# Packed edge lists for the two convolutions, and constant products between the real ones

## The diff under test

The lists are packed: the 106,250 edges stand one behind the other in 831 tiles, whatever block they are of, and a convolution gathers 831 tiles in place of 880. A tile that holds the edges of two blocks is multiplied once for each, so there are 831 + 48 = 879 steps; a table row gives each step's block and another its ring slot. The key of an edge is now its whole destination, and the one-hot matrix compares it with the lane plus 128 times the block. In the first convolution ScalarE copies each step's key column into its place (one register load and one 128x1 copy per step); the second uses the same copies. The ring has 64 slots; SyncE counts the landed tiles in their order, and VectorE waits for them ahead of the one-hot matrix. TensorE loads the slot into a register, and behind each real product come three products of a constant (128x128 identity by 128x512 of zeros, half precision), written into a PSUM bank that nothing reads. The table rows are made at the start of the stage before the first convolution.

```diff
 
 
 CUT_A = cut(2, 4)
-CUT_B = cut(1, 22)
+TB = -(-EDGES // P)
+UB = 22
+SB = TB + NB - 1
+CUT_B = Cut(1, 1, SB, TB, TB + 2, UB, SB // UB)
+RB = 64
 HB = 64
 MB = HB + NB
...
     ch.link(v.tensor_single_scalar(r.blk_i[:], key[:], 7, ALU.arith_shift_right))
-    ch.link(v.tensor_copy(r.blk[:], r.blk_i[:]))
+    if size.K > 1:
+        ch.link(v.tensor_copy(r.blk[:], r.blk_i[:]))
+    else:
...
-    ch.link(v.tensor_scalar(r.sup_i[0:MB, :], r.cum[0:MB, EW:EW + 1], float(size.K - 1), None, ALU.add))
-    ch.link(v.tensor_single_scalar(r.sup_i[0:MB, :], r.sup_i[0:MB, :], size.K.bit_length() - 1, ALU.arith_shift_right))
-    v.tensor_copy(r.sups[0:MB, :], r.sup_i[0:MB, :]).then_inc(r.s_sups, 1)
+    if size.K > 1:
+        ch.link(v.tensor_scalar(r.sup_i[0:MB, :], r.cum[0:MB, EW:EW + 1], float(size.K - 1), None, ALU.add))
+        ch.link(v.tensor_single_scalar(r.sup_i[0:MB, :], r.sup_i[0:MB, :], size.K.bit_length() - 1, ALU.arith_shift_right))
+        v.tensor_copy(r.sups[0:MB, :], r.sup_i[0:MB, :]).then_inc(r.s_sups, 1)
+    else:
+        v.tensor_copy(r.sups[0:MB, :], r.cum[0:MB, EW:EW + 1]).then_inc(r.s_sups, 1)
     dve.wait_ge(r.s_base, nth + 1)
     ch.link(v.tensor_scalar(r.base[0:MB, :], r.ps_base, float(size.K), None, ALU.mult))
     ch.link(v.tensor_scalar(r.first[0:MB, :], r.cum[0:MB, 0:EW], r.base[0:MB, 0:1], None, ALU.add))
     ch.step(v.tensor_single_scalar(r.first[0:HB, :], r.first[0:HB, :], BIT, ALU.arith_shift_right))
     ch.link(v.tensor_single_scalar(r.first[HB:MB, :], r.first[HB:MB, :], (1 << BIT) - 1, ALU.bitwise_and))
     v.tensor_copy(r.parts[0:MB, :], r.first[0:MB, :]).then_inc(r.s_first, 1)
-    ch.link(v.tensor_tensor(r.cum_lane[0:HB, :], r.ps_base[0:HB, :], r.sups[0:HB, :], ALU.add))
+    if size.K > 1:
+        ch.link(v.tensor_tensor(r.cum_lane[0:HB, :], r.ps_base[0:HB, :], r.sups[0:HB, :], ALU.add))
+    else:
+        ch.link(v.tensor_tensor(r.sup_i[0:HB, :], r.ps_base[0:HB, :], r.cum[0:HB, EW:EW + 1], ALU.add))
+        ch.link(v.tensor_single_scalar(r.sup_i[0:HB, :], r.sup_i[0:HB, :], P.bit_length() - 1, ALU.arith_shift_right))
+        ch.link(v.tensor_copy(r.cum_lane[0:HB, :], r.sup_i[0:HB, :]))
+        ch.link(v.scalar_tensor_tensor(r.cum_lane[0:HB, :], r.cum_lane[0:HB, :], 1.0, r.lane[0:HB, :], ALU.add, ALU.add))
     v.tensor_scalar(r.ends[0:HB, :], r.sup[0:HB, 0:CUT_B.NSUP], r.cum_lane[0:HB, 0:1], None, ALU.is_ge).then_inc(r.s_ends, 1)
     for c in range(CHUNKS):
...
+def gather_tiles(pool, table, rows, records, s_pass, s_rows, s_out):
+
+    for t in range(TB):
+        s = t % RB
+        if t >= RB:
+
+            pool.wait_ge(s_out, t - RB + NB)
+            pool.sem_inc(s_pass, 1)
+        pool.indirect_dma_start(
+            out=rows[:, s * D:(s + 1) * D], out_offset=None, in_=table,
+            in_offset=bass.IndirectOffsetOnAxis(ap=records[:, t, 0:1], axis=0)).then_inc(s_rows[s], 16)
+
+
...
+def step_tables(nc, dve, ch, m, tmp):
+
+    v = nc.vector
+    count, block = tmp
+    one = m.ones_f[0:1, 0:1].to_broadcast([1, SB])
+    ch.step(v.tensor_tensor_scan(count[:], one, one, 0.0, ALU.mult, ALU.add))
+    ch.step(v.tensor_scalar(m.first_of[:], m.lane_row[:, 0:NB], float(P), None, ALU.mult))
+    ch.link(v.tensor_copy(block[:], m.etab_b[:]))
+    ch.step(v.tensor_scalar(m.etab_b[:], block[:], -1.0, float(NB - 1), ALU.mult, ALU.add))
+    ch.link(v.tensor_tensor(count[:], count[:], block[:], ALU.subtract))
+    ch.link(v.tensor_scalar_min(count[:], count[:], float(TB)))
+    ch.link(v.tensor_scalar(m.tile_b[:], count[:], -1.0, None, ALU.add))
+    ch.link(v.tensor_single_scalar(m.slot_b[:], m.tile_b[:], RB - 1, ALU.bitwise_and))
+    ch.link(v.tensor_single_scalar(m.slot_b[:], m.slot_b[:], D.bit_length() - 1, ALU.logical_shift_left))
+
+
+STEP_LINKS = 9
+
...
+def convolution(nc, m, stage, table, expand):
 
     with ExitStack() as stack:
         cx = Ctx(nc, stack, stage, Arena(m.big, m.free, BIG))
-        G, K, NSUP, NT, _, UN, STEPS = CUT_B
-        rows = [cx.sb(f"rows{s}", [P, G, D]) for s in range(UN)]
-        key = cx.sb("key", [P, NT])
-        onehot = [cx.sb(f"onehot{p}", [P, G, P]) for p in range(2)]
+        rows = cx.sb("rows", [P, RB * D])
+        key = cx.sb("key", [P, TB])
+        onehot = [cx.sb(f"onehot{p}", [P, P]) for p in range(2)]
         ps_o = [cx.pb(f"ps_o{p}", [P, D]) for p in range(2)]
+        ps_idle = cx.pb("ps_idle", [P, 512])
+        still = cx.sb("still", [P, 512], BF16)
+        FILL = 3
+        s_still = cx.sem("still")
         s_pass = cx.sem("pass")
-        s_rows = [cx.sem(f"rows_in{s}") for s in range(UN)]
-        s_used = [cx.sem(f"rows_used{s}") for s in range(UN)]
-        s_key = cx.sem("key")
-        s_hot = cx.sem("hot")
-        s_acc = cx.sem("acc")
+        s_rows = [cx.sem(f"rows_in{s}") for s in range(RB)]
+        s_tiles = cx.sem("tiles")
+        s_key, s_local = cx.sem("key"), cx.sem("local")
+        s_hot, s_out, s_acc = cx.sem("hot"), cx.sem("out"), cx.sem("acc")
         block = stack.enter_context(nc.Block())
+        ROUNDS = SB // UB
+        REST = SB - ROUNDS * UB
 
         @block.gpsimd
         def _(pool):
-            gather_rows(pool, CUT_B, table, rows, m.records, s_pass, s_rows, s_used)
+            gather_tiles(pool, table, rows, m.records, s_pass, s_rows, s_out)
+
+        @block.sync
+        def _(sp):
+            sp.sem_inc(s_tiles, NB - 1)
+            with sp.Fori(0, TB // RB) as i:
+                for s in range(RB):
+                    sp.wait_ge(s_rows[s], (i + 1) * 16)
+                    sp.sem_inc(s_tiles, 1)
+            for s in range(TB % RB):
+                sp.wait_ge(s_rows[s], (TB // RB + 1) * 16)
+                sp.sem_inc(s_tiles, 1)
 
         @block.tensor
         def _(pe):
-            with pe.Fori(0, STEPS) as i:
-                for s in range(UN):
-                    u, p = i * UN + s, s % 2
-                    pe.wait_ge(s_rows[s], (i + 1) * (16 * G))
-                    pe.wait_ge(s_hot, u + 1)
-                    pe.wait_ge(s_acc, i * UN + max(s - 1, 0))
-                    for j in range(G):
-                        ins = nc.tensor.matmul(ps_o[p][:], onehot[p][:, j, :], rows[s][:, j, :],
-                                               start=j == 0, stop=j == G - 1)
-                    ins.then_inc(s_used[s], 1)
+            def step(u, p):
+
+                slot = pe.value_load(m.slot_b[0:1, bass.ds(u, 1)], min_val=0, max_val=(RB - 1) * D)
+                pe.wait_ge(s_hot, u + 1)
+                wait(pe, s_acc, u - 1)
+                nc.tensor.matmul(ps_o[p][:], onehot[p][:], rows[:, bass.ds(slot, D)], start=True, stop=True).then_inc(s_out, 1)
+                for _ in range(FILL):
+                    nc.tensor.matmul(ps_idle[:], m.ident_h[:], still[:], start=True, stop=True)
+
+            pe.wait_ge(s_still, 1)
+            for u in range(UB):
+                step(u, u % 2)
+            with pe.Fori(1, ROUNDS) as i:
+                for s in range(UB):
+                    step(i * UB + s, s % 2)
+            for u in range(ROUNDS * UB, SB):
+                step(u, u % 2)
+
+        if expand:
+            @block.scalar
+            def _(act):
+                act.wait_ge(s_key, 1)
+
+                def local(u):
+
+                    t = act.value_load(m.tile_b[0:1, bass.ds(u, 1)], min_val=0, max_val=TB - 1)
+                    nc.scalar.activation(m.local[:, bass.ds(u, 1)], key[:, bass.ds(t, 1)], ACT.Copy).then_inc(s_local, 1)
+
+                with act.Fori(0, ROUNDS) as i:
+                    for s in range(UB):
+                        local(i * UB + s)
+                for u in range(ROUNDS * UB, SB):
+                    local(u)
 
         @block.vector
         def _(dve):
             v = nc.vector
-            v.tensor_copy(key[:], m.records[:, 0:NT, 1]).then_inc(s_key, 1)
-            dve.wait_ge(s_key, 1)
-
-            def hot(u, s):
-                v.tensor_scalar(onehot[s % 2][:, 0, :], m.lane_row[:], key[:, bass.ds(u, 1)], None, ALU.is_equal)\
-                    .then_inc(s_hot, 1)
-
-            def add(u, s, used):
-
-                b = dve.value_load(m.etab_b[0:1, bass.ds(u, 1)], min_val=0, max_val=NB - 1)
-                dve.wait_ge(s_used[s], used)
+            if expand:
+                v.tensor_copy(key[:], m.records[:, 0:TB, 1]).then_inc(s_key, 1)
+
+            v.memset(still[:], 0.0).then_inc(s_still, 1)
+
+            def block_of(u):
+                return dve.value_load(m.block_b[0:1, bass.ds(u, 1)], min_val=0, max_val=NB - 1)
+
+            def hot(u, p, b):
+
+                if expand:
+                    dve.wait_ge(s_local, u + 1)
+                dve.wait_ge(s_tiles, b + (u + 1))
+                v.tensor_scalar(onehot[p][:], m.lane_row[:], m.first_of[:, bass.ds(b, 1)], m.local[:, bass.ds(u, 1)],
+                                ALU.add, ALU.is_equal).then_inc(s_hot, 1)
+
+            def add(u, p, b):
+
+                dve.wait_ge(s_out, u + 1)
                 wait(dve, s_acc, u)
```

(64 more changed lines are left out.)

## What the kernel has to compute

```python
def _gcn_conv(x, edge_index, W, b, num_nodes):
    ...
    loop = jnp.arange(num_nodes, dtype=src.dtype)
    src = jnp.concatenate([src, loop])
    dst = jnp.concatenate([dst, loop])
    deg = jax.ops.segment_sum(jnp.ones_like(dst, dtype=x.dtype), dst, num_segments=num_nodes)
    dis = jnp.where(deg > 0, jax.lax.rsqrt(jnp.maximum(deg, 1.0)), 0.0)
    norm = dis[src] * dis[dst]
    h = x @ W
    msg = h[src] * norm[:, None]
    out = jax.ops.segment_sum(msg, dst, num_segments=num_nodes)
    return out + b
...
z = _gcn_conv(x, edge_index, W1, b1, n)
z = _gcn_conv(z, edge_index, W2, b2, n)
z = jnp.where(z >= 0, z, prelu_a[None, :] * z)
```

## Where the time went without the edit

| | before |
|---|---|
| time, median of 3 runs | 6161.37 us (6158.58 to 6168.01) |
| the profiled execution, its own time | 6161.16 us |
| its span | 6159.4 us |
| mean granted clock of TensorE | 0.794 |
| TensorE (PE) busy | 4893.6 us (79%) |
| VectorE (DVE) busy | 3106.6 us (50%) |
| ScalarE (ACT) busy | 1767.9 us (29%) |
| GpSimd (POOL) busy | 4100.8 us (67%) |

### One profiled run, no edit

One profiled execution on the slowest core, in us unless ns is written; L12 is line 12 of the kernel. 1 busy time (PEld: TensorE's weight loads), 2 busy tenths in 40 slices (PEclk: granted clock), 3 DMA queues, 4 the chain that ended last, 5 costly groups with the idle time before them and its releaser, 6 DMA issues. The chain is left out here.

```text
span 6159.4 us, 106941 instructions
## 1 busy us (share of the span) xinstructions
PE 4893.6 (79%) x22999; PEld 3373.0 (55%) x23000; DVE 3106.6 (50%) x9154; ACT 1767.9 (29%) x4052; POOL 4100.8 (67%) x4266
## 2 busy tenths in 40 slices
PE   5589978888887659999947887777688877773799
PEld 3433357777776649999933333333233333333798
DVE  7677755555554651111155555555455555547344
ACT  0037745555554225555520000000100000000454
POOL 5777767777776577777766777777577777752111
PEclk8889989999999559999976666666566666655899
DMA  6100034444447331111153333333533333344210
GB/s 204 45 1 1 1 86 108 108 108 107 107 108 91 135 102 45 38 37 37 35 173 98 105 105 105 105 105 105 115 105 105 105 105 105 105 82 155 71 35 25
DMA packets 302607, 541.21 MB, mean 88 GB/s; under 512 B 97036, under 2 KB 201706, under 8 KB 301841
## 3 DMA queue, kind: packets, MB, share of 16 engines
q0 software_dynamic: 184336, 395.71, 25.1%
q1 hardware_dynamic: 102880, 130.25, 6.4%
q10 hardware_dynamic: 15264, 13.90, 0.6%
HBM read 443.44 MB, written 97.84 MB: 88 GB/s over the span
## 5 line engine op out<-in xcount | busy, mean ns | idle before, releaser
L851 PE MATMUL conv_ps_o<-all_big 128*128 128x256 f32 x3520 | 1764.7, 613 | 508.1 <-DMA all_big<-table,all_big 269.4
L523 POOL DMA_INDIRECT all_big<-table,all_big x1760 | 1667.6, 947 | 608.5 <-issue 535.6
L851 PEld LDWEIGHTS conv_ps_o<-all_big 128*128 128x128 f32 x3520 | 789.0, 275 | 1483.5 <-DVE all_big L862 1124.6
L871 DVE TENSOR_TENSOR all_big<-all_big,conv_ps_o 128x256 f32 x1760 | 740.9, 421 | 1090.7 <-PE conv_ps_o L851 999.6
L538 POOL DMA_INDIRECT all_big<-table,all_big x928 | 884.7, 953 | 323.4 <-issue 252.7
L197 POOL DMA_INDIRECT list_b<-first_place_b x831 | 808.4, 973 | 318.6 <-issue 261.2
L670 ACT ACTIVATE all_big<-all_big 128x128 f32<-128x128 bf16 x928 | 493.9, 602 | 323.8 <-PE att_ps_o L624 323.4
L197 POOL DMA_INDIRECT list_a<-all_big x425 | 421.4, 991 | 179.8 <-issue 133.4
L862 DVE TENSOR_SCALAR all_big<-all_lane_row,all_big 128x128 f32<-128x128 f32 x1760 | 529.8, 301 | 15.0 <-issue 14.9
L624 PE MATMUL att_ps_o<-all_big 128*128 128x257 f32 x1856 | 482.7, 406 | 29.2 <-DVE all_big L785 27.8
L785 DVE SCALAR_TENSOR_TENSOR all_big<-all_big,att_ps_o 128x257 f32 x464 | 224.2, 483 | 374.9 <-ACT all_big L686 143.6
(11 more groups left out here) (356 smaller groups left out, 6315.4 us busy)
## 6 DMA issues: line engine op xcount, KB each, us to landing
all_big<-table,all_big POOLq DMA_INDIRECT x2688, 2.8
slots<-all_big SPq DMA_DIRECT2D x1, 13568.0 KB
ea_x<-slots SPq DMA_DIRECT2D x106, 128.0 KB
results<-ea_y ACTq DMA_DIRECT2D x106, 128.0 KB
list_b<-first_place_b POOLq DMA_INDIRECT x831, 2.1
table<-all_big SPq DMA_DIRECT2D x50, 256.0 KB
all_big<-in_e0w SPq DMA_DIRECT2D x1, 8192.0 KB
all_big<-in_e0w SPq DMA_DIRECT2D x2, 4096.0 KB, 16.9
```

What stands on the lines that cost most here:

```text
L523: pool.indirect_dma_start(out=rows[s][:, j, :], out_offset=None, in_=table, in_offset=bass.IndirectOffsetOnAxis(ap=records[:, u * G + j, 0 ...
L851: ins = nc.tensor.matmul(ps_o[p][:], onehot[p][:, j, :], rows[s][:, j, :], start=j == 0, stop=j == G - 1)
L871: v.tensor_tensor(acc, acc, ps_o[s % 2][:], ALU.add).then_inc(s_acc, 1)
```

## Measured

Run time went up by 0.77%.

The changed kernel takes 6208.06 us (median of 4 runs, 6206.76 to 6217.39), the kernel before beside it 6163.3 us: a ratio of 1.0077, interval 1.0065 to 1.009. It is some 45 us slower (6208.06 - 6163.3), where 6075 us was forecast.

The account below looks back on a forecast made before the run. TensorE was taken to bound both convolutions at 1.20 us per step, a gain of 46 us each, 92 us; some ten small operations beforehand add 6 us: 6161 - 92 + 6 = 6075 us, range 6035 to 6175.

Parts of the forecast that it names:

- the gathers on GpSimd set the pace before: Both convolutions, old kernel: each gather takes 0.95 us busy plus 0.30 us issue, 80 or 81 in 100 us whatever the clock.
- packing pays 123 us: Both convolutions: 49 fewer gathers each, 49 x 2 x 1.25 us = 123 us, if a step takes at most 1.18 us.
- VectorE's 1.1 to 1.2 us per step: Convolution step on VectorE: one-hot 0.30, add 0.42 and register load about 0.45 us, together 1.1 to 1.2 us.
- the 1055 us of the forecast: Each convolution after the change: 879 steps x 1.20 us = 1,055 us against 1,101, a gain of 46 us.
- TensorE at 1.22 us a step: Convolution step on TensorE: constant products 0.70 plus real pair 0.52 = 1.22 us, taken as 1.20 for overlap with weight loads.
- Its price of 0.23 us for a constant product: TensorE: a half-precision product of 512 columns costs 0.23 us (380.7 us / 1624), read from a stretch at clock 0.98.
- A clock near full: TensorE in the convolutions: the three constant products keep it busy, lifting the granted clock from 0.61 to 0.71 to near full.
- it brings nothing back: Convolutions: the half-speed clock cost little before, as GpSimd set the pace, so a fuller clock returns nothing more.
- ScalarE under 0.75 us: First convolution only, per step: one register load of 0.45 us and one tiny copy under 0.30, so under 0.75 us.
- The 6 us for the step tables: Before the first convolution: some ten small operations over an 879-element row on one partition add about 6 us.
- The way named for a slower result: TensorE's unhidden ring-slot register load adds some 0.1 us: 1.32 us a step, 6285 us in all; slower had chance 0.18.

## Looking back

### Why the prediction was wrong

The prediction said 6075 us, faster; 6208 us were measured, 45 us slower than the kernel before. The main cause is VectorE: its own instructions make a step of 1.25 us in the first convolution and 1.22 in the second, and each turn of its loop of 22 steps takes 1.14 us more, where the packed lists could pay only with steps of 1.18 us on average, turns included. With every second register load of a block number on VectorE left out (some steps then add the sums of the wrong block) and all else as in the change, the kernel took 6010 us against 6155 for the kernel before: the whole gain of packing, and more, was there as soon as VectorE was quick enough.

Two steps of the prediction failed: it took TensorE for the slowest engine of a step and put VectorE too low, and it had no term for the turns of the loop. Point by point:

- That the gathers on GpSimd set the pace before, 1.25 us each, whatever the clock, was right. The old lists with the constant products ran at a full clock and took 0.9994 of the time before.
- That packing pays 123 us if a step takes at most 1.18 us was right as a condition. With half the register loads a convolution took 1043 us for 831 gathers, against 1119 and 1117 us before.
- VectorE's 1.1 to 1.2 us per step is the term that was mis-sized. It was put together from 0.30 for the one-hot matrix, 0.42 for the add and 0.45 for the register load. Measured: 0.34 us from the start of the add to that of the next one-hot matrix, 0.34 for the one-hot matrix itself, now with two operands indexed by registers, and 0.57 of register load and the waits behind it: 1.25 us. The new step also has more register arithmetic and one wait more in the second convolution (for the landed tile), two in the first (also for ScalarE's copy); that would fit 1.22 against 1.25 us, but no run separates them. Above 1.18 by 0.07, over 879 steps that is 61 us of the first convolution.
- The sum had no term for the turns of the loop. Before, they were covered: the old steps could go at 1.07 us and caught up between turns, as the gathers came only every 1.25. After, VectorE had no slack, so each turn went straight into the time. With 87 turns instead of 39 in each convolution the kernel took 6320 us, 0.96 us per added turn in the first convolution and 1.31 in the second, 1.14 on average. So 39 turns of the change are 37 and 51 us, and 61 + 37 = 98 of the 109 us between the 1152 us of the first convolution and the 1043 us that the gathers allow; for the second it is 35 + 51 = 86 of 89 us. Against the 1055 us of the forecast the two took 97 and 77 us more: 44 and 18 by the longer steps (0.05 and 0.02 x 879), 37 and 51 by the turns. The rest was not taken apart.
- The forecast put TensorE at 1.22 us a step, by its overlaps at 1.20, and took that as the pace. It was the wrong bound, and too high: with half the register loads left out one real product followed the other after 1.10 us, three constant ones between. A sum of busy times counts their overlaps twice. Its price of 0.23 us for a constant product was said to come from a stretch at a clock of 0.98; the products behind it, half of them of 416 columns and not 512, ran between 390 and 793 us and none in that stretch. The constant products taken out of the change made it 0.35% slower, not faster.
- A clock near full was right (1.00 in both windows), and for the old lists so was that it brings nothing back. With packed lists the constant products are worth 0.35%. Without them the clock was 0.53, a usual step still took 1.25 us, and the one step of a round that has no register load ahead of its add took 0.93 us instead of 0.63 in a round that was read, and 0.92 and 0.78 on average in the two convolutions: 39 x (0.29 + 0.15) = 17 us, the whole of the difference.
- ScalarE under 0.75 us was right: one copy every 0.73 us. The 6 us for the step tables, for which the prediction named no source, were not to be seen: between the start of the last product of the first experts' first layer and the first gather of the convolutions lie 180.6 us before and 179.0 us after.
- The way named for a slower result, a register load of TensorE that isn't hidden, was not what happened: the 1.10 us per step had that load in it. It was the right kind of cost on the wrong engine; that the kernel did come out slower does not speak for it.

What stays open is how the 0.57 us divides between the register load, the arithmetic on registers and the waits, and why it is 0.57 where the add before had 0.45; only the whole was measured, and that it goes where the load goes.

### What to carry to other kernels

Once a pacing engine gets less to do, every other engine's circle has to be priced in full: from start to start in the timeline, with register loads, waits and loop turns, and not busy times or one cheap example of a load. A cost that is covered by slack today (here 1.14 us per loop turn, 39 turns in each convolution) comes due as soon as the slack is spent. Unrolling helped here only as long as the body wasn't loaded anew: 10, 22 and 44 steps a round took 6320, 6208 and 6314 us.

### What the runs showed of the hardware

- A loop body of 44 steps instead of 22 made VectorE's turn 4.27 us long instead of 1.72, with 2.39 MB instead of 0.76 on a queue that carries instructions. The Trainium skill, "Runtime: NRT & Kernel Launch", section "Instruction fetch mechanics", adds that this is one reason to prefer full unrolling; the runs show the opposite for a half-way step, as 44 was slower than 22. A full unrolling wasn't tried.
- Most of the turn is not the branch. The Trainium skill, "Advanced Engine Details and Errata", section "Control Flow Timing", gives about 108 ns for a compare-and-branch. The trace has 1.72 us of idle time at a turn with two register loads, and 0.57 us at a step with one; twice 0.57 leaves, as an estimate, 0.58 us for branch, counter and waits. In the second convolution the same gap was 1.44 us where the loop was entered and 1.23 us where it was left, both without a jump back, so that by estimate some 0.3 to 0.5 of the usual 1.70 us go with the jump back (behind the loop the places in the table are fixed numbers, which saves register arithmetic too):

```profile
4477.55 0.35 DVE L942 TENSOR_SCALAR all_big<-all_lane_row,second_first_of,second_local 128x128 f32<-128x128 f32 x1 [1.44 <-PE conv_ps_o L897]
...
5555.61 0.35 DVE L942 TENSOR_SCALAR all_big<-all_lane_row,second_first_of,second_local 128x128 f32<-128x128 f32 x1 [1.23 <-PE conv_ps_o L897]
```

- Kernels of nearly the same pace had different granted clocks. With the same real products and no constant ones the clock was 0.53 at steps of 1.25 us, with TensorE busy for 88%, and 0.82 at steps of 1.18 us, busy for 69% (a product takes less time at the higher clock). Whether the pace, the pauses or the products themselves made the difference, the runs don't tell.
